# Turns of the identity in front of eight TensorE steps of the first two samples

**Trace summary.** The page is one execution under the profiler, slowest core; times in us unless marked ns, Lnnn a source line. Parts: engine busy times, 40 slices in busy tenths (PEclk is TensorE's granted clock), DMA queues, the critical chain, the costliest instruction groups (busy, mean ns, idle before and its releaser), DMA issues.

```text
span 2770.2 us, 58709 instructions
## 1 busy us (share of the span) xinstructions
PE 2700.3 (97%) x20992; PEld 2477.8 (89%) x20992; DVE 2348.8 (85%) x8054; ACT 2336.0 (84%) x6156; POOL 1047.3 (38%) x1298
## 2 busy tenths in 40 slices
PE   4899999999999999999999999999999999999988
PEld 4799999999999999999999999999999999999986
DVE  6688888888888888888888888888888888888876
ACT  3688888888888888888888888888888888888876
POOL 2333433433433433433433433433433433433433
PEclk8999999999999999999999999999999999999999
DMA  3000000000000000000000000000000000000000
GB/s 118 1 9 9 16 17 9 16 17 9 16 17 9 17 17 9 17 17 9 16 17 9 17 16 9 16 15 10 17 11 14 16 9 17 16 9 13 9 5 16
DMA packets 24594, 43.34 MB, mean 16 GB/s; under 512 B 3696, under 2 KB 6512, under 8 KB 24304
## 3 DMA queue, kind: packets, MB, share of 16 engines
q1 hardware_dynamic: 24304, 39.60, 4.3%
HBM read 22.81 MB, written 16.78 MB: 14 GB/s over the span
## 4 chain that ended last, share of the span: by engine, by line
PE 94%; DVE 3%; ACT 2%; POOL 1%; issue 0%; DMA 0%; POOLq 0%; SPq 0%; DVEq 0%
PE banks L904 18%; PE banks L898 18%; PE banks L899 17%; PE banks L891 16%; PE banks L916 13%; PE banks L1133 4%; PE banks L1114 4%; PE banks L979 2%; PE banks L1144 1%; PE banks L999 1%; DVE probs_t L657 0%; DVE probs L766 0%; ACT probs L570 0%; DMA probs_t<-in_L_gnn_a_dram 0%; DVE probs L810 0%
## 5 line engine op out<-in xcount | busy, mean ns | idle before, releaser
L916 PE MATMUL banks<-ident,probs 128*128 128x128 f32 x3072 | 450.6, 277 | 28.6 <-DVE probs L766 15.8
L916 PEld LDWEIGHTS banks<-ident,probs 128*128 128x128 f32 x3072 | 351.5, 141 | 61.2 <-DVE probs L766 24.5
L465 POOL TENSOR_TENSOR var_eps<-mean_var,eps 128x2 f32<-128x2 f32 x256 | 61.1, 239 | 864.8 <-DVE mean_var L754 864.8
L891 PE MATMUL banks<-h_buf,probs_t 128*128 128x256 f32 x1536 | 377.3, 382 | 1.0 <-ACT probs_t L576 0.8
L483 POOL TENSOR_TENSOR hid_low<-hid_t,hid_high 128x512 fp32r<-128x512 f32 x128 | 165.4, 1292 | 448.1 <-ACT hid_high L546 448.1
L891 PEld LDWEIGHTS banks<-h_buf,probs_t 128*128 128x128 f32 x1536 | 273.6, 191 | 29.9 <-ACT probs_t L576 2.0
L898 PE MATMUL banks<-w_full_high,hid_high 128*128 128x258 f32 (+1 forms) x1024 | 268.7, 295 | 7.8 <-DVE w_full_low L664 7.6
L570 ACT ACTIVATE probs<-probs,shift 128x256 f32<-128x256 f32 x512 | 256.8, 509 | 10.2 <-DVE probs L801 2.4
L899 PE MATMUL banks<-w_full_low,hid_high 128*128 128x258 f32 (+1 forms) x1024 | 257.3, 283 | 0.0
L625 ACT ACTIVATE probs<-probs,top 128x256 f32<-128x256 f32 x512 | 254.3, 501 | 1.7 <-DVE top L851 1.7
L801 DVE SCALAR_TENSOR_TENSOR probs<-probs 128x256 f32<-128x256 f32 x512 | 197.7, 418 | 25.0 <-ACT probs L564 19.9
(11 more groups left out here) (170 smaller groups left out, 9366.1 us busy)
## 6 DMA issues: line engine op xcount, KB each, us to landing
out_dram<-y_out SPq DMA_DIRECT2D x64, 256.0 KB, 2.1
x_even<-in_x_dram SPq DMA_DIRECT2D x32, 256.0 KB, 2.8
x_odd<-in_x_dram SPq DMA_DIRECT2D x32, 256.0 KB, 2.7
probs_t<-in_L_gnn_mlp_w_dram SPq DMA_DIRECT2D x2, 512.0 KB, 7.3
probs<-in_L_gnn_W_fc_dram SPq DMA_DIRECT2D x1, 1024.0 KB, 8.8
y_out<-in_L_gnn_W_dram SPq DMA_DIRECT2D x2, 256.0 KB, 5.4
probs_t<-in_L_gnn_a_dram SPq DMA_DIRECT2D x2, 256.0 KB, 6.9
hid_t<-in_L_gnn_a_fc_dram SPq DMA_DIRECT2D x1, 512.0 KB, 8.9
```

Source lines behind the costliest of these rows:

```text
L891: mm = pe.matmul(out, a, b, start=(k == 0), stop=(k == len(lhs) - 1))
L916: tr = pe.transpose(bank[:, b * 2 * P + a * P:b * 2 * P + (a + 1) * P], src[:, a, b * P:(b + 1) * P], ident[:, :])
```

**Timings so far.**

| | before |
|---|---|
| time, median of 3 runs | 2772.68 us (2771.62 to 2772.91) |
| the profiled execution, its own time | 2772.29 us |
| its span | 2770.2 us |
| PE busy | 2700.3 us (97%), 20992 instructions |
| PEld busy | 2477.8 us (89%) |
| DVE busy | 2348.8 us (85%) |
| ACT busy | 2336.0 us (84%) |
| POOL busy | 1047.3 us (38%) |
| chain that ended last | PE 94%, DVE 3%, ACT 2%, POOL 1% |

**Computes.**

```python
# layer 0
h = jnp.maximum(_layernorm(x, axis=-1), 0.0)
x = x + _L0_gnn_ref(h, adj, L0_gnn_W, L0_gnn_a)      # masked graph attention, relu
# layer 1: mlp1, unmasked attention of width 512, elu + residual, mlp2, masked attention, elu + residual
h = jnp.maximum(_layernorm(x, axis=-1), 0.0)
x = x + _L1_gnn_ref(h, adj, ...)
# layer 2
h = jnp.maximum(_layernorm(x, axis=-1), 0.0)
x = x + _L2_gnn_ref(h, adj, L2_gnn_W, L2_gnn_a)      # masked graph attention, elu
# layer 3
h = jnp.maximum(_layernorm(x, axis=-1), 0.0)
x = x + _L3_gnn_ref(h, adj, ...)                     # four heads, output projection, layer norm

def _gat(inp, adj_mask, W, a):
    h = jnp.matmul(inp, W)
    e = leaky_relu(f1[:, :, None] + f2[:, None, :], ALPHA)   # f1, f2 = h @ halves of a
    att = softmax(where(adj_mask > 0, e, NEG_INF), axis=2)
    return elu(jnp.einsum('bij,bjf->bif', att, h))
```

**Change tried.** TensorE's `setup` is filled with eight entries. Each issues a number of transposes of the 128 by 128 identity into the second bank of the last lane, in front of one step of sample 0 or 1; the key is (sample, step, index). There are 16 + 46 + 18 + 18 + 9 + 48 + 20 + 7 = 182 of them. The keys of the other engines' tables get the sample as a first item, which is 0 throughout.

```diff
+        FILLERS = {(0, "turn", 0): 16, (0, "project", 0): 46, (0, "turn_probs", 0): 18, (0, "turn", 1): 18,
+                   (1, "turn", 0): 9, (0, "rows", 0): 48, (0, "turn_probs", 3): 20, (1, "turn_probs", 3): 7}
...
             for first, step, i in order(engine, SAMPLES):
-                if first == 0 and (step, i) in left:
-                    left.pop((step, i))()
+                if (first, step, i) in left:
+                    left.pop((first, step, i))()
...
+            def keep_busy(turns):
+
+                def make():
+                    for _ in range(turns):
+                        pe.transpose(banks[LANES - 1][1][:, 0:P], ident[:, :], ident[:, :])
+                return make
...
                      "scores": scores, "turn_heads": turn_heads, "mix_heads": mix_heads, "turn_inv": turn_inv,
-                     "out_project": out_project}, {})
+                     "out_project": out_project},
+                {step: keep_busy(turns) for step, turns in FILLERS.items()})
```

More of the change, by code:

```diff
@@ L509, in _ @@
                        "out": out},
-                {("rstd", 1): remainders("first", "up"), ("hid_low", 0): remainders("full"),
-                 ("finish_full", 0): remainders("down", "gats"), ("rstd", 2): remainders("heads")})
+                {(0, "rstd", 1): remainders("first", "up"), (0, "hid_low", 0): remainders("full"),
+                 (0, "finish_full", 0): remainders("down", "gats"), (0, "rstd", 2): remainders("heads")})
         @block.scalar
@@ L646, in _ @@
                         "turn_inv": turn_inv},
-                {("turn", 0): rounding("first"), ("project", 0): rounding("up"), ("turn", 1): rounding("full"), ("rows", 0): rounding("down", "gats"),
-                 ("mix_full", 0): rounding("heads")})
+                {(0, "turn", 0): rounding("first"), (0, "project", 0): rounding("up"), (0, "turn", 1): rounding("full"), (0, "rows", 0): rounding("down", "gats"),
+                 (0, "mix_full", 0): rounding("heads")})
         @block.vector
@@ L881, in _ @@
                       "out_project": out_project},
-                {("norm_low", 0): masks_and_folds, ("hid_low", 0): fold_full, ("finish_full", 0): fold_rest})
+                {(0, "norm_low", 0): masks_and_folds, (0, "hid_low", 0): fold_full, (0, "finish_full", 0): fold_rest})
         @block.tensor
```

**Predicted.** The prediction took TensorE's start-up, mostly at half clock, to set the end: 2772.7 us, less 7.5 for work at a raised clock, plus 0.5 for delays by early fillers, gives 2765.7 us; range 2760 to 2771.5 us.

**After the run.** Change in run time: -0.18%.

| | before | after |
|---|---|---|
| time, median of 17 runs each | 2773.27 us (2771.29 to 2774.68) | 2767.80 us (2765.07 to 2770.68) |
| the profiled execution, its own time | 2772.29 us | 2767.52 us |
| its span | 2770.2 us | 2765.7 us |
| PE busy, instructions | 2700.3 us, 20992 | 2714.5 us, 21174 |
| first store of an output issued at | 197.27 us | 191.25 us |

The ratio is 0.9982, with a 95% interval of 0.9976 to 0.9989: 5.5 us less by the medians, a small and clear gain of 0.18%.

A forecast was written before the change was run, and what follows sets the result against it.

The forecast's parts named there:

- TensorE's start-up sets the end, the rest doesn't: TensorE waits in the first 130 us, is busy from 140 us; the end moves by what the start-up saves or loses.
- Slow work of layer 0 on the path: Sample 0's start-up: halving the half-clock work saves 1.4 us at the first projection, 0.5 + 1.7 at the probabilities' turn and mix.
- The rounding and folding on VectorE doesn't shorten: VectorE's work between 39 and 50 us stays as long; a reason to take two thirds of 11 us, about 7.5.
- About 2 us for the first rows of layer 1: Sample 0's first rows of layer 1: halving their slow work on TensorE saves about 2 us.
- Turn and mix of layer 1, about 2.5 us: Turn and mix that follow the first rows of layer 1 on sample 0's path: about 2.5 us saved.
- Perhaps 3 us later: Later in the start-up, where TensorE is nearly saturated: perhaps 3 us saved.
- 0.5 us that the early fillers cost: Before the clock first rises a turn costs about 0.27 us, so early fillers may delay steps: 0.5 us added in all.
- the 11 us: The most that halving the slow work on sample 0's path could win in the start-up; two thirds, about 7.5 us, was taken.

The follow-up runs named there:

- second profile of the change: The unedited change run once more against the kernel before, beside the kernel with one transpose in each place: 2767.21 against 2772.93 us, ratio 0.9979.

**Why the prediction came near, and which steps missed.**

The main cause of the 5.5 us is TensorE's clock in the start-up. With the full counts of fillers the eight products of sample 0's first mix took 1.99 us instead of 3.72 us, and the kernel 2767.8 instead of 2773.27 us (2767.21 against 2772.93 us when measured again). With one transpose in each of the same eight places the products took 3.78 us and the kernel 2772.75 us, ratio 1.0000; with fillers only behind the turn of layer 1 they took 3.78 us too. So neither the places nor the presence of an instruction matter, only the work that fills the waits. By the page "TensorE: Matmul & The Clock Gate" of the Trainium skill (Part 1, "What's actually happening") the throttled state of TensorE's clock is the default, and activity releases it. The products' 1.99 and 3.78 us agree.

The forecast was 7 us less by its sum (2765.7 us); by the medians it was 5.5, or 0.18%. The prediction held more than 0.2% the likelier (0.66) and gave 0.28 to a change within 0.2%, which is what came.

- **TensorE's start-up sets the end, the rest doesn't.** Held. TensorE is busy without a gap from 120 us on (20.00 of 20 us from 120 to 140; before the change 18.85), and the stores keep their interval of 41.76 to 41.78 us. What is won by then stays: 6.0 us at the first store in one profile and 5.2 in the other, against 197.27 us before.
- **Slow work of layer 0 on the path: 1.4 for the projection, 2.2 for the turn and mix of the probabilities.** Right in size. The turn of layer 1 came 4.1 us earlier, in the second profile of the change 3.5; about 0.6 of the 4.1 is weights that were ready earlier in that execution (the first projection began at 14.32 instead of 14.88 us). With only the four groups of fillers up to that turn (16, 46, 18 and 18 transposes) the kernel took 3.0 us less, by the medians more than half of the whole.
- **The rounding and folding on VectorE doesn't shorten, but doesn't take the gain away.** Held: the rows behind it began 4.4 us earlier, when the turn of layer 1 came 4.1 earlier.
- **About 2 us for the first rows of layer 1.** This failed. From their first product to the turn of the probabilities behind them it took 11.66 us before (50.57 to 62.23) and 11.39 after (46.17 to 57.56): 0.3 us. The 48 turns ended 2.2 us before the rows could begin, and the clock fell 0.9 us into the rows. The prediction took it that a slow stretch follows a wait of 3 to 8 us; 2.2 us were enough here. There was also less to win: before the change the clock rose within these rows by itself, from 54.6 us on, and they took 7.60 us to the next step, with the change 7.33. Without the 48 turns they took 8.19 us, but the kernel 2766.87 us, ratio 0.9981: the 48 bring nothing to the whole that can be measured.
- **Turn and mix of layer 1, about 2.5 us.** Right for TensorE's own work, mis-sized on the path: from the start of the turn to the end of the mix it took 7.29 us before and 5.13 after, 2.2 us less. But sample 0's next step on TensorE waits for ScalarE, and from the turn to that step it was 9.94 us before and 9.17 after, only 0.8 us (0.55 in the second profile of the change).
- **Perhaps 3 us later.** Mis-sized. The last stretch at half clock moved from 100 to 110 us (clock 0.66) to 90 to 110 us (0.92 and 0.91) and part of it went; from that next step of sample 0, 5.4 us ahead at 66.73 us, to the first store, 6.0 us ahead, only 0.6 us came on top (0.75 in the second profile). The stretch at 70 to 80 us, where no filler stands, ran at a granted clock of 0.83 before and after.
- **0.5 us that the early fillers cost.** None was seen: the 16 took 3.67 us at half clock and ended before the first turn could start, and after each of the eight groups TensorE still waited 0.5 to 2.7 us. A turn also took less than the 0.13 us at full and 0.27 us at half clock that were assumed: 0.11 (46 in 5.18 us) and 0.23 (16 in 3.67 us).

So the 11 us, an estimate of what the full clock everywhere on the path would win, were cut by a third to 7.5, where half came. The cut was made for the rounding and folding on VectorE and for waits that grow. Such waits took 1.4 of the 2.2 us at the mix, but more was missing at the first rows of layer 1 (1.7 us) and later (2.4 us), where the clock was still at half for part of the time. Fillers that end 2 us ahead of a step don't hold the clock for it in every execution. After a wait of 2.67 us before the first projection it held, after one of 2.48 us, with the first four groups alone, it fell within the projection. That the total came within 1.5 us is therefore in part luck.

What stays open is how the gain is shared among the later groups. With the first four groups alone 3.0 us were won, with the last four alone 1.6 (interval of the ratio 0.9984 to 1.0002), and the differences between them are as large as those between executions of one kernel.

**What to carry to other kernels.**

Where TensorE waits several microseconds at a time during the start-up and is saturated afterwards, dummy turns in the waits win back part of what the half clock costs on the first sample's path, here 5.5 of an estimated 11 us. It is won once per kernel; with more samples it should stay the same, as TensorE is busy without a gap after the start-up, but no run here had another number of samples. Count them so that they end shortly before the step at the full clock's pace (0.11 us for a 128 by 128 turn in float32 here), and check in the trace that the step still waits after them; no run here moved a group closer to its step. Try first the earliest waits: by the medians these carried more than half, and the largest group could be left out.

**What the runs showed of the hardware.**

- **The moment at which the clock rises or falls is not fixed by the program.** The same 46 turns, behind the same work, took 5.18, 5.18, 6.64 and 7.19 us in four executions, since the clock rose at different times: before 6.5 us in the first two, near 10 and near 11 us in the others. In the kernel without the 48 it held through 30 to 40 us (1.00), and with them it was 0.83 there, though nothing differs in the program before. The same page and part of the Trainium skill calls the window in which activity is judged free-running and says that the transition point therefore varies by 500 ns either way; these executions agree that it varies, but by 3.5 us and more. This also makes one profile a poor judge of one group of fillers.
- **The PEclk column can mislead at the start.** Before the change it reads 1.00 for 20 to 30 us (the line below has PE alone), while the eight products there took 3.72 us, nearly twice their 2.00 us at 69.5 us. The durations of known products tell the clock.
- **A matmul of two columns was no cheap filler.** Each became two instructions, and 182 of them made the kernel 31 us slower than before. In the one execution with a profile, which took 7116 us, a filler cost 0.81 us and a whole turn 0.41.

```profile
20.00:30.00 10.00, 4.84 (x12) 1.00 0.69 220
```
